# Four engines' instruction orders relaid from the first product to the third pass, with x batch 1 loaded ahead of w1

## Chip, cores and metric

The kernel runs on one core of a Trainium2 chip. The metric is the device time of one execution in microseconds, the median of several runs.

## What is computed

x is (8, 512, 256) in fp32. Two residual layers follow each other, each on the layer norm of its input:

```python
# attention over windows of W = 128 tokens, each with the window before it
qkv = ln(x) @ w_attn.T                      # q, k, v of 256; q = q / W
sim = q @ k2.T                              # k2: window before + own window
sim = where(keep, sim, 0)                   # causal, at most W back
x = x + (square(relu(sim)) @ v2) @ w_o.T
# FFN with ternary weights, h = 704
q3(w) = clip(round(w / (mean|w| + 1e-8)), -1, 1)
hidden = sigmoid(ln(x) @ q3(w1).T) * (ln(x) @ q3(w2).T)
x = x + hidden @ q3(w3).T
```

## The kernel before

One batch (512 tokens, four blocks of 128) is one pass. Every fp32 product is made of parts: an operand is split into `hi` (ScalarE copies PSUM to an fp32r tile) and `lo` (VectorE subtracts hi from the same bank), and `three` sums hi*hi, hi*lo, lo*hi. Two weights are composed at the start: `m` = wq^T wk and `wvo` = wv^T wo^T, so that attention per batch b needs z (`z_products`, from xT), u (`u_products`, from xT and wvo), `scores` (xT and z), `mask` (VectorE), `squares` (ScalarE), `at_low` (GpSimd), `attend` (at and u); its result is added to x by `add_half` or `add_attention` (VectorE), normalised into xn2, transposed to x2T, and goes through `up` (w1 and w2, six parts n = 0 to 5), `gates` (Sigmoid on ScalarE), `hidden` (VectorE), `hid_high` (ScalarE), `hid_low` (GpSimd) and `down`.

Ahead of that the ternary weights are built: `abs_sums` (ScalarE, Abs with a sum, in before's order w1, its tail, w2, its tail, then w3), `abs_sum` (TensorE), `thresholds` and `compare` (VectorE) into above and below tiles; `turn_ternary` (TensorE) transposes them into PSUM in nine fills of `FILL_BANKS`, `drain_ternary` (ScalarE) evicts each, and `copy_w3` and `copy_w12` (GpSimd) make f16 copies.

Each engine has its order written out by hand, and engines meet by counting semaphores; an instruction waits in its engine's queue with all that stands behind it. Bank order is kept by `a_drained`: `turn_of` gives the count at which a product's turn starts (`FIRST_TURNS`: XT 0 at 0, ZT 0 at 2, UV 0 at 4, XT 1 at 6, SC 0 at 8, ZT 1 at 10, YA 0 at 12, UV 1 at 14, X2T 0 at 16), and `a_take` makes TensorE wait until the same a_bank was emptied. The two a_banks are shared by z, u, scores and attend; `turn(1, XT)` uses up_bank[1], `turn(0, X2T)` uses d_bank.

SyncE issues the loads in the order of lines 241 to 252, then the other batches of x in a loop, each after the one before it has landed, then the transfers of `spread1` and `spread2`, which bring transposed 32x32 blocks (`turned1`, `turned2` by VectorE's `turn1` and `turn2`) into order for batches 3 and up (x) and 1 and up (x2). Batches 0 to 2 of xn are transposed by TensorE.

Before the loops each engine has a straight part (batch 0 and the start of batch 1), then `first_step`, then `step(2)`, then a hardware loop over `step(i)` for i = 3 to 6, `step(7)` and a tail. `step(a)` overlaps attention of batch a with `up` of batch a - 1 and `down` of batch a - 2.

## Time and profile before

| | us |
|---|---|
| median of 3 runs | 234.68 (234.67 to 236.75) |
| the profiled execution | 235.19 |
| its span | 233.2 |

The span is the part that the profiler's records cover. TensorE (PE) is busy for 97% of it, its weight loads (PEld) for 78%, VectorE (DVE) for 81%, ScalarE (ACT) for 55%, GpSimd (POOL) for 53%. The end of a matmul is modelled, so a busy TensorE is not one at its peak. An entry in square brackets in a timeline is the engine's idle time before the row and what ended it.

### The profile page before, as it was taken

Reading aid. Unit: us, or ns where it says so; the run is one execution under the profiler, and the core shown is the slowest. Engines: PE = TensorE matmul, PEld = TensorE weight load, DVE = VectorE, ACT = ScalarE, POOL = GpSimd, SP = SyncE. Lnnn points to the kernel's source line nnn. Section 1 sums busy time; section 2 is a strip of 40 time slices with the busy share of each in tenths; the row PEclk is TensorE's granted clock in tenths of the full one; section 3 lists DMA queues with packets and bytes.
Section 4 is the critical chain, followed back from the end, with each engine's and each line's share of the span. In section 5 each row is a group of like instructions: output and inputs, shape, how many; then the busy total and the mean of one; then the engine's idle time right before and its main releaser. Section 6 shows DMA issues by size and latency. Waiting matters only on the chain.

```text
span 233.2 us, 4478 instructions
## 1 busy us (share of the span) xinstructions
PE 225.9 (97%) x1434; PEld 182.5 (78%) x1434; DVE 187.9 (81%) x400; ACT 127.4 (55%) x232; POOL 122.8 (53%) x141
## 2 busy tenths in 40 slices
PE   7989998999989999999999999999999999999995
PEld 7879798887877589777987689758977798769574
DVE  2699987799897998799897989799888946584353
ACT  2575747745354654657444646546445645455461
POOL 2252974956826744378435742576435821566250
PEclk9999999999999999999999999999999999999999
DMA  6983441000406030330306030511214040200202
GB/s 196 344 281 107 166 125 60 0 4 1 90 0 167 17 74 19 74 106 3 87 1 179 0 90 0 140 40 38 52 37 143 0 93 1 90 4 0 90 0 90
DMA packets 17661, 17.54 MB, mean 75 GB/s; under 512 B 1136, under 2 KB 17392, under 8 KB 17648
## 3 DMA queue, kind: packets, MB, share of 16 engines
q1 hardware_dynamic: 17104, 16.85, 25.6%
q10 hardware_dynamic: 544, 0.52, 0.6%
q8 instruction: 7, 0.11, 0.2%
q14 instruction: 6, 0.05, 0.1%
...
## 4 chain that ended last, share of the span: by engine, by line
PE 74%; DVE 14%; DMA 4%; issue 2%; POOL 2%; ACT 1%; SPq 1%; DVEq 0%; POOLq 0%
PE up L457 31%; PE a_bank L342 26%; PE d_bank L482 15%; DMA xs<-in_L_attn_x_dram 4%; DVE xn L837 4%; DVE stats L818 2%; DVE zw_lo L843 1%; DVE above L1004 1%; DVE hid L964 1%; POOL rstd L1140 1%; DVE below L1004 1%; POOL at_lo L1162 1%; PE a_bank L482 1%; POOL hid_lo L1155 1%; DVE turned L851 1%
## 5 line engine op out<-in xcount | busy, mean ns | idle before, releaser
L1155 POOL TENSOR_TENSOR hid_lo<-hid,hid_hi 128x512 f16<-128x512 f32 x39 | 50.8, 1309 | 30.8 <-ACT hid_hi L686 30.6
L457 PE MATMUL up<-x2T_hi,w12T 128*128 128x512 f32 x176 | 54.0, 425 | 0.6 <-ACT w12T L700 0.6
L964 DVE TENSOR_TENSOR hid<-up,gate 128x512 f32<-128x512 f32 (+1 forms) x48 | 32.8, 683 | 18.7 <-ACT gate L676 17.5
L457 PE MATMUL up<-x2T_lo,w12T 128*128 128x512 f16 (+1 forms) x176 | 46.6, 383 | 0.0
L676 ACT ACTIVATE gate<-up 128x512 f32<-128x512 f32 x40 | 23.9, 597 | 35.6 <-PE up L457 35.6
L837 DVE TENSOR_SCALAR xn<-xs,mv,rstd 128x256 f32<-128x256 f32 (+1 forms) x64 | 40.2, 708 | 3.3 <-POOL rstd L1140 2.9
L457 PEld LDWEIGHTS up<-x2T_hi,w12T 128*128 128x128 f32 x176 | 31.9, 189 | 8.5 <-ACT w12T L700 0.8
L1162 POOL TENSOR_TENSOR at_lo<-sc_sq,at_hi 128x512 fp32r<-128x512 f32 (+1 forms) x16 | 19.0, 1207 | 35.5 <-ACT at_hi L668 35.4
L457 PEld LDWEIGHTS up<-x2T_lo,w12T 128*128 128x128 f16 (+1 forms) x176 | 15.8, 109 | 20.5 <-issue 11.3
L686 ACT ACTIVATE hid_hi<-hid 128x512 fp32r<-128x512 f32 x40 | 25.2, 629 | 11.8 <-DVE hid L964 11.6
L342 PE MATMUL a_bank<-zw_hi,xT_hi 128*128 128x256 f32 (+2 forms) x88 | 28.1, 319 | 1.1 <-DVE sc_pos L914 0.8
L818 DVE BATCH_NORM_STATS2 stats<-xs 128x6 f32<-128x256 f32 (+1 forms) x64 | 23.2, 411 | 5.3 <-DMA xs<-in_L_attn_x_dram 4.1
L482 PE MATMUL d_bank<-w3T,hid_hi 128*128 128x256 f32 x155 | 27.0, 293 | 0.0
L342 PE MATMUL a_bank<-zw_hi,xT_lo 128*128 128x256 f32 (+2 forms) x88 | 26.8, 305 | 0.0
L342 PE MATMUL a_bank<-zw_lo,xT_hi 128*128 128x256 f32 (+2 forms) x88 | 26.7, 304 | 0.0
L1137 POOL TENSOR_SCALAR veps<-mv 128x2 f32<-128x2 f32 (+1 forms) x25 | 7.0, 279 | 32.9 <-DVE mv L824 32.0
L482 PE MATMUL d_bank<-w3T,hid_lo 128*128 128x256 f16 x155 | 24.2, 275 | 0.0
L482 PEld LDWEIGHTS d_bank<-w3T,hid_hi 128*128 128x128 f32 x155 | 22.5, 189 | 1.6
L1140 POOL TENSOR_TENSOR rstd<-veps,neg_half 128x2 f32<-128x2 f32 (+1 forms) x25 | 21.0, 840 | 2.1
L342 PEld LDWEIGHTS a_bank<-zw_hi,xT_hi 128*128 128x128 f32 x88 | 16.6, 188 | 1.9 <-DVE sc_pos L914 1.0
L342 PE MATMUL a_bank<-u_hi,at_hi 128*128 128x256 f32 x56 | 17.2, 308 | 0.4 <-DVE zw_lo L843 0.4
L342 PEld LDWEIGHTS a_bank<-zw_hi,xT_lo 128*128 128x128 f32 x88 | 16.6, 188 | 0.6
...
## 6 DMA issues: line engine op xcount, KB each, us to landing
...
w_n<-turned SPq DMA_DIRECT2D x24, 128.0 KB, 2.7
wat<-turned SPq DMA_DIRECT2D x20, 128.0 KB, 2.7
...
```

The source lines that it names most:

```text
L342: last = pe.matmul(out_ap, l, r, start=(at == 0), stop=(at == n - 1))
L457: last = pe.matmul(up_bank[n % 2][g][:, :], w[:, k, c, :], part[:, k, :], start=(lows == 0 and k == 0), stop=(lows == 1 and k == KD - 1))
L482: last = pe.matmul(home, part[:, j * P:(j + 1) * P], w[:, n, :], start=(n == 0 and q == 0 and (j % 2 == 0 or apart)), stop=(n == NU - 1 an ...
L676: g = act.activation(gate[:, n % 2, :], up_bank[n % 2][0][:, :], ACT.Sigmoid, scale=1.0 / FFN_UP)
L686: act.activation(hid_hi[:, n, :], hid[:, n % 2, :], ACT.Copy).then_inc(hid_hi_ready, 1)
L818: dve.bn_stats(stats[:, j, :], xblk(b, j)).then_inc(stats_done, 1)
L837: dve.tensor_scalar(dst, src, mv[:, j, 0:1], rstd[:, j:j + 1], ALU.subtract, ALU.mult).then_inc(xn_ready, 1)
L964: dve.tensor_tensor(hid[rows, n % 2, :], up_bank[n % 2][1 if n < HC else 0][rows, :], gate[rows, n % 2, :], ALU.mult).then_inc(hid_ready, 1)
L1137: pool.tensor_scalar(veps[:, blocks], mv[:, blocks, 1], LN_EPS, up ** -2, ALU.add, ALU.mult)\
L1140: pool.tensor_tensor(rstd[:, blocks], veps[:, blocks], neg_half[:, blocks], ALU.pow).then_inc(rstd_ready, 1)
L1155: pool.tensor_tensor(o, i, h.bitcast(F32), ALU.subtract).then_inc(hid_lo_ready, 1)
L1162: pool.tensor_tensor(at_lo[:, h, cols], sc_sq[:, h, cols], at_hi[:, h, cols].bitcast(F32), ALU.subtract).then_inc(at_lo_ready, 1)
```

## The change

No product, eviction or copy is added or removed. SyncE's load of x batch 1 moves ahead of both loads of w1. `u_products(0)` writes up_bank[0] rather than the a_banks. `scores(0)` waits for both z lows of batch 0, `scores(1)` for the u lows of batch 1. Several helpers take a range of halves. `first_step` is dissolved on all four engines, `step(2)` on ScalarE, VectorE and GpSimd, and their calls are written out in new orders; TensorE's `step(2)` and the orders of the loop (i = 3 to 6), of `step(7)` and of the tail stay. On TensorE, `scores(1)` moves ahead of `up(0, 0)`, fills 3 to 5 ahead of `turn(0, X2T)`, the first half of u ahead of the first absolute sum, and `attend(1)` is split into halves.

The diff, cut to its core (left out: the `halves` and `chunks` arguments of the helpers, `abs_sum3(k)`, which is the body of the old w3 loop, and definitions that only moved to an earlier place, with `first_stats(b)` for the wait and the statistics of `stats_ahead`):

```diff
@@ -210,6 +210,8 @@
                 return up_bank[1][h]
             if isinstance(b, int) and (b, stage) == (0, X2T):
                 return d_bank[h]
+            if isinstance(b, int) and (b, stage) == (0, UV):
+                return up_bank[0][h]
             return a_bank[h]
 
         def xT_of(b):
@@ -244,9 +246,9 @@
             sp.dma_start(wat[:, 2 * KD:3 * KD, :], w_attn[2 * D:3 * D, :].rearrange("(c p) d -> p c d", p=P))\
               .then_inc(wv_loaded, 16)
             sp.wait_ge(x_loaded, 16)
+            sp.dma_start(xblk(1, 0, NB).rearrange("p (j d) -> p j d", j=NB), x_dram[:, 1]).then_inc(x_loaded, 16)
             sp.dma_start(w12_n[:, 0:HC, :], w1[0:HC * P, :].rearrange("(c p) d -> p c d", p=P)).then_inc(w1_loaded, 16)
             sp.dma_start(w12_n[TAIL:P, 2 * HC, :], w1[HC * P:H, :]).then_inc(w1_loaded, 16)
-            sp.dma_start(xblk(1, 0, NB).rearrange("p (j d) -> p j d", j=NB), x_dram[:, 1]).then_inc(x_loaded, 16)
             sp.dma_start(w12_n[:, HC:2 * HC, :], w2[0:HC * P, :].rearrange("(c p) d -> p c d", p=P)).then_inc(w2_loaded, 16)
             sp.dma_start(w12_n[0:TAIL, 2 * HC, :], w2[HC * P:H, :]).then_inc(w2_loaded, 16)
             sp.dma_start(w3_n[:, :, :], w3.rearrange("(c p) h -> p c h", p=P)).then_inc(w3_loaded, 16)
@@ -306,11 +308,15 @@
             def a_take(b, stage, h, need=None):
 
 
-                if isinstance(b, int) and (b, stage) in ((1, XT), (0, X2T)):
+                if isinstance(b, int) and (b, stage) in ((0, UV), (1, XT), (0, X2T)):
 
 
                     return bank_of(b, stage, h)
                 if isinstance(b, int) and (b, stage) == (0, SC):
+
+                    pe.wait_ge(a_drained, turn_of(b, ZT, B - 1) + 2)
+                    return a_bank[h]
+                if isinstance(b, int) and (b, stage) == (1, SC):
 
                     pe.wait_ge(a_drained, turn_of(b, UV, B - 1) + h + 1)
                     return a_bank[h]
...
@@ -532,48 +539,48 @@
             compose(up_bank[0][1], lambda c: wat[:, 2 * KD + c, :], lambda c: woT[:, c, :])
             pe.wait_ge(comp_done, 1)
             z_products(0)
+            pe.wait_ge(comp_done, 2)
+            u_products(0, (0,))
             abs_sum(0)
-            pe.wait_ge(comp_done, 2)
-            u_products(0)
+            u_products(0, (1,))
             turn(1, XT, xn1, xn1_ready)
+            scores(0)
             abs_sum(1)
-            scores(0)
             z_products(1)
             pe.wait_ge(consts_ready, 3)
             pe.wait_ge(ternary_ready, 2)
-            turn_ternary((0, 1))
+            turn_ternary((0,))
+            abs_sum(2)
+            turn_ternary((1,))
             attend(0)
-            abs_sum(2)
-            u_products(1)
             pe.wait_ge(ternary_ready, 4)
             turn_ternary((2,))
+            u_products(1)
+            pe.wait_ge(tails_ready, 2)
+            turn_ternary(range(3, len(FILLS12)))
             pe.wait_ge(total_ready, 3)
             turn(0, X2T, xn2, xn2_ready)
-            pe.wait_ge(tails_ready, 2)
-            turn_ternary(range(3, len(FILLS12)))
-
-            def first_step():
-
-                up(0, 0)
-                scores(1)
-                up(0, 1)
-
-                pe.wait_ge(ternary_ready, 6)
-                pe.wait_ge(below3_ready, 2)
-                turn_ternary((len(FILLS12), len(FILLS12) + 1))
-                up(0, 2)
-                turn_ternary((len(FILLS12) + 2,))
-                attend(1)
-                up(0, 3)
-
-                pe.wait_ge(prep_drained, N_FILLS)
-                pe.wait_ge(xn1_ready, 3 * NB)
-                for k in range(KD):
-                    for j in range(NB):
-                        last = pe.transpose(d_bank[k][:, j * P:(j + 1) * P], xn1[:, j, k * P:(k + 1) * P], ident[:, :])
-                    last.then_inc(xT2_full, 1)
-                up(0, 4)
-                up(0, 5)
+            scores(1)
+            up(0, 0)
+            up(0, 1)
+            attend(1, (0,))
+
+            pe.wait_ge(ternary_ready, 6)
+            pe.wait_ge(below3_ready, 2)
+            turn_ternary((len(FILLS12), len(FILLS12) + 1))
+            up(0, 2)
+            turn_ternary((len(FILLS12) + 2,))
+            attend(1, (1,))
+            up(0, 3)
+
+            pe.wait_ge(prep_drained, N_FILLS)
+            pe.wait_ge(xn1_ready, 3 * NB)
+            for k in range(KD):
+                for j in range(NB):
+                    last = pe.transpose(d_bank[k][:, j * P:(j + 1) * P], xn1[:, j, k * P:(k + 1) * P], ident[:, :])
+                last.then_inc(xT2_full, 1)
+            up(0, 4)
+            up(0, 5)
 
             def step(a):
 
...
@@ -717,60 +728,54 @@
             act.wait_ge(comp_full, 2)
             act.activation(woT[:, :, :].rearrange("p k d -> p (k d)"), d_bank[1][:, :], ACT.Copy).then_inc(wo_turned, 1)
             x_high(0)
+            act.wait_ge(comp_full, 3)
+            act.activation(wvo_hi, up_bank[0][1][:, :].rearrange("p (k d) -> p k d", k=KD), ACT.Copy).then_inc(comp_hi, 1)
+            z_high(0, (0,))
             act.wait_ge(part_zeroed, 1)
             act.wait_ge(w1_loaded, 32)
             abs_sums(0, 0, HC, slice(0, P))
-            act.wait_ge(comp_full, 3)
-            act.activation(wvo_hi, up_bank[0][1][:, :].rearrange("p (k d) -> p k d", k=KD), ACT.Copy).then_inc(comp_hi, 1)
             abs_sums(1, 2 * HC, 1, slice(TAIL, P))
-            z_high(0)
+            z_high(0, (1,))
             act.wait_ge(w2_loaded, 32)
             abs_sums(PS, HC, HC, slice(0, P))
-            u_high(0, (0,))
+            u_high(0)
+            x_high(1)
             abs_sums(PS + 1, 2 * HC, 1, slice(0, TAIL))
-            u_high(0, (1,))
-            x_high(1)
+            act.wait_ge(w3_loaded, 16)
+            abs_sum3(0)
             squares(0, 0)
+            abs_sum3(1)
+            z_high(1, (0,))
             squares(0, 1)
-            z_high(1)
-            drain_ternary((0, 1))
-            act.wait_ge(w3_loaded, 16)
-            for k in range(KD):
-                act.activation(above3[:, k, 0:H], w3_n[:, k, :], ACT.Abs, accum_out=abs_part[:, 2 * PS + k:2 * PS + k + 1])\
-                   .then_inc(part_ready, 1)
-            u_high(1)
-            drain_ternary((2,))
-            x2_high(0)
-            drain_ternary(range(3, len(FILLS12)))
-
-            def first_step():
-                gates(0, 0)
-                hid_high(0, 0)
-                squares(1, 0)
-                squares(1, 1)
-                gates(0, 1)
-                hid_high(0, 1)
-                drain_ternary((len(FILLS12), len(FILLS12) + 1))
-                gates(0, 2)
-                hid_high(0, 2)
-                drain_ternary((len(FILLS12) + 2,))
-                gates(0, 3)
-                x2nd_high()
-                hid_high(0, 3)
-                gates(0, 4)
-                gates(0, 5)
-
-            def step(a, ahead, first=False):
+            z_high(1, (1,))
+            drain_ternary((0,))
+            u_high(1, (0,))
+            drain_ternary((1, 2))
+            u_high(1, (1,))
+            drain_ternary((3, 4))
+            x2_high(0, (0,))
+            drain_ternary((5,))
+            x2_high(0, (1,))
+            squares(1, 0)
+            gates(0, 0)
+            gates(0, 1)
+            squares(1, 1)
+            hid_high(0, 0)
+            drain_ternary((len(FILLS12),))
+            gates(0, 2)
+            hid_high(0, 1)
+            drain_ternary((len(FILLS12) + 1, len(FILLS12) + 2))
+            gates(0, 3)
+            x2nd_high()
+            gates(0, 4)
+            hid_high(0, 2)
+
+            def step(a, ahead):
                 f, g = a - 1, a - 2
                 z_high(a)
-                if first:
-                    hid_high(0, 4)
-                else:
-                    hid_high(g, 5)
+                hid_high(g, 5)
                 u_high(a, (0,))
                 u_high_behind_scores(a, 2)
-                if first:
-                    hid_high(g, 5)
                 tail_stack(g)
                 x2_high_landed(f)
                 u_high_behind_scores(a, 3)
@@ -792,8 +797,31 @@
                 gates(f, 5)
                 hid_high(f, 4)
 
-            first_step()
-            step(2, True, True)
+            z_high(2)
+            hid_high(0, 3)
+            u_high(2, (0,))
+            gates(0, 5)
+            hid_high(0, 4)
+            u_high_behind_scores(2, 2)
+            hid_high(0, 5)
+            x2_high_landed(1)
+            tail_stack(0)
+            u_high_behind_scores(2, 3)
+            squares(2, 0)
+            gates(1, 0)
+            squares(2, 1)
+            gates(1, 1)
+            hid_high(1, 0)
+            x_high_landed(3, 0)
+            hid_high(1, 1)
+            gates(1, 2)
+            x_high_landed(3, 1)
+            hid_high(1, 2)
+            gates(1, 3)
+            hid_high(1, 3)
+            gates(1, 4)
+            hid_high(1, 4)
+            gates(1, 5)
             with act.Fori(3, B - 1) as i:
                 step(i, True)
             step(B - 1, False)
...
@@ -981,93 +1039,63 @@
             dve.tensor_tensor(m_lo[:, :, :].rearrange("p k d -> p (k d)"), d_bank[0][:, :],
                               m_hi[:, :, :].rearrange("p k d -> p (k d)").bitcast(F32), ALU.subtract).then_inc(comp_done, 1)
             x_low(0)
-            dve.wait_ge(x_loaded, 32)
-            block_stats(1, stats1, stats1_done)
-            moments(1, stats1, stats1_done, mv1, mv1_ready)
+            stats_ahead(1)
             dve.wait_ge(comp_hi, 2)
             dve.tensor_tensor(wvo_lo, up_bank[0][1][:, :].rearrange("p (k d) -> p k d", k=KD), wvo_hi.bitcast(F32),
                               ALU.subtract).then_inc(comp_done, 1)
-
...
-
             z_low(0, (0,))
+            normalise(1, mv1, rstd1, rstd1_ready, 3, xn1, xn1_ready)
             thresholds(0, slice(TAIL, P))
             z_low(0, (1,))
-            normalise(1, mv1, rstd1, rstd1_ready, 3, xn1, xn1_ready)
-            u_low(0, (0,))
             dve.wait_ge(thr_ready, 4)
             compare(above12[:, 0:HC, :], w12_n[:, 0:HC, :], thr, 0, ALU.is_gt)
-            u_low(0, (1,))
+            u_low(0)
             x_low(1)
             dve.wait_ge(caps_ready, 4)
             mask(0, 0)
             thresholds(1, slice(0, TAIL))
+            compare(below12[:, 0:HC, :], w12_n[:, 0:HC, :], nthr, 0, ALU.is_lt)
             mask(0, 1)
-            compare(below12[:, 0:HC, :], w12_n[:, 0:HC, :], nthr, 0, ALU.is_lt)
             dve.wait_ge(thr_ready, 8)
             compare(above12[:, HC:2 * HC, :], w12_n[:, HC:2 * HC, :], thr, 1, ALU.is_gt)
-            z_low(1, (0,))
+            z_low(1)
             compare(below12[:, HC:2 * HC, :], w12_n[:, HC:2 * HC, :], nthr, 1, ALU.is_lt)
-            z_low(1, (1,))
-            add_attention(0)
+            add_half(0, 0)
+            half_stats(0, 0)
+            add_half(0, 1)
+            half_moments(0, 0)
+            half_stats(0, 1)
+            half_moments(0, 1)
             thresholds(2)
-            normalise(0, mv2, rstd2, rstd2_ready, 1, xn2, xn2_ready, (0, 1))
-            normalise(0, mv2, rstd2, rstd2_ready, 2, xn2, xn2_ready, (2, 3))
+            norm2(0, 0, False)
+            norm2(0, 1, False)
             u_low(1)
+            first_stats(2)
             x2_low(0)
+            mask(1, 0)
+            mask(1, 1)
+            moments(2, stats1, stats1_done, mv1, mv1_ready)
             dve.wait_ge(thr_ready, 10)
             compare(above3[:, :, 0:H], w3_n[:, :, :], thr, 2, ALU.is_gt)
             compare(above3[:, :, H:H3], w3_n[:, :, HC * P:H], thr, 2, ALU.is_gt)
-
...
-
-            def first_step():
-                hidden(0, 0)
-                mask(1, 0)
-                mask(1, 1)
-                stats_ahead(2)
-                hidden(0, 1)
-                norm1(2, False)
-                hidden(0, 2)
-                add_attention(1)
-                hidden(0, 3)
-                x2nd_low()
-                norm2(1, 0)
-                norm2(1, 1)
-                hidden(0, 4)
-
-            def step(a, ahead, first=False):
+            hidden(0, 0)
+            norm1(2, False)
+            add_half(1, 0)
+            hidden(0, 1)
+            half_stats(1, 0)
+            add_half(1, 1)
+            half_moments(1, 0)
+            half_stats(1, 1)
+            hidden(0, 2)
+            half_moments(1, 1)
+            hidden(0, 3)
+            x2nd_low()
+            norm2(1, 0)
+            norm2(1, 1)
+
+            def step(a, ahead):
                 f, g = a - 1, a - 2
-                if first:
-                    z_low(a, (0,))
-                    turn2(1)
-                    hidden(0, 5)
-                    z_low(a, (1,))
-                else:
-                    z_low(a)
+                z_low(a)
                 if ahead:
                     stats_ahead(a + 1)
                 u_low(a, (0,))
@@ -1105,8 +1133,41 @@
                     turn2(a)
                 hidden(f, 5)
 
-            first_step()
-            step(2, True, True)
+            z_low(2, (0,))
+            turn2(1)
+            z_low(2, (1,))
+            first_stats(3)
+            hidden(0, 4)
+            moments(3, stats1, stats1_done, mv1, mv1_ready)
+            hidden(0, 5)
+            u_low(2, (0,))
+            u_low_behind_scores(2, 2)
+            mask_block(2, 2)
+            norm1(3, True, (0, 1))
+            x2_low_landed(1)
+            norm1(3, True, (2, 3))
+            mask(2, 0)
+            turn1(3)
+            u_low_behind_scores(2, 3)
+            mask_block(2, 3)
+            hidden(1, 0)
+            add_ffn(0)
+            hidden(1, 1)
+            add_half(2, 0)
+            half_stats(2, 0)
+            add_half(2, 1)
+            half_moments(2, 0)
+            half_stats(2, 1)
+            x_low_landed(3, 0)
+            half_moments(2, 1)
+            hidden(1, 2)
+            norm2(2, 0)
+            x_low_landed(3, 1)
+            hidden(1, 3)
+            norm2(2, 1)
+            hidden(1, 4)
+            turn2(2)
+            hidden(1, 5)
             with dve.Fori(3, B - 1) as i:
                 step(i, True)
             step(B - 1, False)
...
@@ -1196,37 +1269,35 @@
             pool.tensor_scalar(below3[:, :, H:H3], w3_n[:, :, HC * P:H], nthr[:, 2:3], None, ALU.is_lt)\
                 .then_inc(below3_ready, 1)
             pool.tensor_scalar(below3[:, :, 0:H], w3_n[:, :, :], nthr[:, 2:3], None, ALU.is_lt).then_inc(below3_ready, 1)
-
...
-
-            def first_step():
-                hid_low(0, 0)
-                at_low(1)
-                inv_std1(2)
-                hid_low(0, 1)
-
-                pool.wait_ge(prep_drained, N_FILLS - 1)
-                copy_w3(0, 2)
-                copy_w3(2, 4)
-                hid_low(0, 2)
-                inv_std2(1)
-                hid_low(0, 3)
-
-                pool.wait_ge(prep_drained, N_FILLS)
-                copy_w3(4, HC)
-                copy_w12((0, 1))
-                hid_low(0, 4)
-                copy_w12(range(2, len(COPIES12)))
+            at_low(1, (0,))
+            inv_std1(2)
+            at_low(1, (1,))
+            hid_low(0, 0)
+            hid_low(0, 1)
+            inv_std2(1, (0,))
+
+            pool.wait_ge(prep_drained, N_FILLS - 1)
+            copy_w3(0, 2)
+            copy_w3(2, 4)
+
+            pool.wait_ge(prep_drained, N_FILLS)
+            copy_w3(4, HC)
+            inv_std2(1, (1,))
+            copy_w12(range(len(COPIES12)))
+            hid_low(0, 2)
+            hid_low(0, 3)
+
+            inv_std1(3)
+            hid_low(0, 4)
+            hid_low(0, 5)
+            at_low(2)
+            hid_low(1, 0)
+            inv_std2(2, (0,))
+            hid_low(1, 1)
+            inv_std2(2, (1,))
+            hid_low(1, 2)
+            hid_low(1, 3)
+            hid_low(1, 4)
 
             def step(a, ahead):
                 f, g = a - 1, a - 2
```

## Rows read from the trace of the kernel before

**Rows 1.** Page, busy us, share of the span and instructions by engine
```profile
PE 225.9 (97%) x1434; PEld 182.5 (78%) x1434; DVE 187.9 (81%) x400; ACT 127.4 (55%) x232; POOL 122.8 (53%) x141
```

**Rows 2.** Windows: length, then busy us of each engine, granted clock, DMA share, GB/s
```profile
10.00:70.00 60.00, 56.94 (x408) 49.54 (x407) 53.44 (x122) 36.10 (x70) 36.52 (x46) 1.00 0.29 91
100.00:125.00 25.00, 25.00 (x154) 19.72 (x153) 22.33 (x48) 13.95 (x26) 13.12 (x15) 1.00 0.22 55
```

**Rows 3.** The chain in order of time: start us, us, what
```profile
94.58 3.59 PE up L457 x16
```

**Rows 4.** Waits of TensorE up to 75 us: total, times, longest
```profile
PE a_bank L342 <- DVE zw_lo L843: 1.6, 4, 1.0
...
PE a_bank L342 <- DVE sc_pos L914: 0.8, 1, 0.8
PE up L457 <- ACT w12T L700: 0.6, 1, 0.6
```

**Rows 5.** Timeline of TensorE: start us, us, engine, line, operation, tiles [idle before]
```profile
13.87 0.28 PE L513 MATMUL d_bank<-abs_part,ones 128*128 128x2 f32 x2
15.13 0.36 PE L342 MATMUL a_bank<-zw_hi,x2T_hi 128*128 128x256 f32 x1 [0.99 <-DVE zw_lo L843]
15.33 0.28 PE L342 MATMUL a_bank<-zw_lo,x2T_hi 128*128 128x256 f32 x1
...
18.10 1.04 PE L333 MATMUL up<-ident,xn 128*128 128x128 f32 x8
...
32.69 1.49 PE L333 MATMUL d_bank<-ident,xn 128*128 128x128 f32 x8
...
35.90 1.20 PE L457 MATMUL up<-x2T_hi,w12T 128*128 128x512 f32 x4 [0.60 <-ACT w12T L700]
...
60.52 0.50 PE L342 MATMUL a_bank<-zw_hi,xT_hi 128*128 128x512 f32 x1 [0.24 <-DVE zw_lo L843]
...
66.28 0.44 PE L342 MATMUL a_bank<-zw_hi,xT_hi 128*128 128x384 f32 x1 [0.83 <-DVE sc_pos L914]
...
68.83 1.09 PE L457 MATMUL up<-x2T_hi,w12T 128*128 128x512 f32 x4
```

**Rows 6.** Timeline of VectorE, the same columns
```profile
11.88 1.41 DVE L818 BATCH_NORM_STATS2 stats<-xs 128x6 f32<-128x256 f32 x4 [1.03 <-DMA xs<-in_L_attn_x_dram]
...
16.43 1.55 DVE L837 TENSOR_SCALAR xn<-xs,mv,rstd 128x256 f32<-128x256 f32 x4
...
18.50 0.95 DVE L1004 TENSOR_SCALAR above<-w_n,thr 128x1280 bf16<-128x1280 f32 x1
...
21.16 0.67 DVE L929 SCALAR_TENSOR_TENSOR sc_pos<-a_bank,cap 128x512 f32<-128x512 f32 x1
...
22.23 0.56 DVE L929 SCALAR_TENSOR_TENSOR sc_pos<-a_bank,cap 128x384 f32<-128x384 f32 x1
...
23.50 1.92 DVE L1004 TENSOR_SCALAR above<-w_n,thr 128x1280 bf16<-128x1280 f32 x1
...
45.21 2.93 DVE L837 TENSOR_SCALAR xn<-xs,mv,rstd 128x256 f32<-128x256 f32 x4 [1.12 <-POOL rstd L1140]
...
53.81 3.24 DVE L837 TENSOR_SCALAR xn<-xs,mv,rstd 128x256 f32<-128x256 f32 x4
...
58.06 1.23 DVE L851 STREAM_TRANSPOSE turned<-xn 128x1024 f32<-128x1024 f32 x1
```

**Rows 7.** Timeline of ScalarE, the same columns
```profile
10.59 1.27 ACT L706 ACTIVATE above<-w_n 128x1280 bf16<-128x1280 f32 x1 [0.58 <-DMA w_n<-in_L_ffn_w_dram]
```

**Rows 8.** Timeline of GpSimd, then the page's DMA issues (count, KB, us to landing)
```profile
33.17 3.90 POOL L1198 TENSOR_SCALAR below<-w_n,nthr 128x1408 bf16<-128x1408 f32 x1
...
55.22 1.55 POOL L1210 CAST w12T<-w12T 128x512 f16<-128x512 f32 x2
...
59.53 2.09 POOL L1210 CAST w12T<-w12T 128x512 f16<-128x512 f32 x4
...
w_n<-turned SPq DMA_DIRECT2D x24, 128.0 KB, 2.7
```

More of the change, by code:

```diff
@@ L344, in three, with z_products @@
                 return last
-            def z_products(b):
+            def z_products(b, halves=range(KD)):
                 x_hi, x_lo = xT_of(b)
@@ L351, in z_products @@
                     pe.wait_ge(x_lo_ready, (b - 1) * KD)
-                for m in range(KD):
+                for m in halves:
                     bk = a_take(b, ZT, m, need=XT if isinstance(b, int) and b < 2 else None)
@@ L356, in z_products, with u_products @@
                                      for k in range(KD)]).then_inc(a_full, 1)
[L358 removed]
+            def u_products(b, halves=range(2)):
                 x_hi, x_lo = xT_of(b)
[L360 removed]
+                for h in halves:
                     bk = a_take(b, UV, h)
@@ L367, in u_products, with scores @@
                     last.then_inc(a_full, 1)
-            def scores(b):
+            def scores(b, halves=range(2)):
                 x_hi, x_lo = xT_of(b)
-                for h, parts in enumerate(([(0, 0, 0), (1, P, 2 * P)], [(3, 2 * P, 0), (2, 2 * P, 2 * P)])):
+                for h in halves:
+                    parts = ([(0, 0, 0), (1, P, 2 * P)], [(3, 2 * P, 0), (2, 2 * P, 2 * P)])[h]
                     bk = a_take(b, SC, h, need=ZT)
@@ L412, in _, with attend @@
                   (3, 3): (1, P), (2, 2): (1, 2 * P), (2, 3): (1, 3 * P)}
-            def attend(b):
-                for h in range(2):
+            def attend(b, halves=range(2)):
+                for h in halves:
                     bk = a_take(b, YA, h, need=UV)
@@ L1155, in hid_low, with at_low @@
                 pool.tensor_tensor(o, i, h.bitcast(F32), ALU.subtract).then_inc(hid_lo_ready, 1)
-            def at_low(b):
-                for h in range(2):
+            def at_low(b, halves=range(2)):
+                for h in halves:
                     cols = slice(0, 512) if h == 0 else slice(P, 512)
```

90 lines of the change are left out of this document (45 added, 45 removed).

## The prediction

> **What bounds the kernel now.** The page's table of engines comes first [rows 1]: TensorE is busy for 97% of the span, VectorE for 81%. That average mixes stages, so the windows come next [rows 2]: in a stretch of the steady loop TensorE is busy for all of its 25 us, between 10 and 70 us for 56.94 of 60. The chain of waits in order of time says the same [rows 3]: from 66 us to the last pass it holds TensorE alone (one of its pieces is shown), while ahead of that it goes from the load of the second x batch through VectorE, ScalarE and GpSimd. The granted clock is 1.00 in both windows, the 2.4 GHz level, so the clock is no part of the account. Nothing that the change does reaches the loop's own work. Whatever it brings is time at which TensorE waits before the first FFN product of batch 1, `up(1, 0)`, which starts at 68.83 us [rows 5]; after that every microsecond gained stays gained, and no more can be had.
>
> How much waiting is that? The waits view of TensorE up to 75 us has, besides the start, 1.6 us on `z_lo`/`wvo_lo`, 0.8 on `sc_pos` and 0.6 on `w12T` [rows 4], 3.0 us in six waits. The ends of matmuls are modelled: a 256-column matmul is shown with 0.28 us while the next begins about 0.12 later, so each wait is some 0.16 longer in truth, 1.0 us together. The timeline adds one that is no idle time at all: the eight transposes of `turn(0, X2T)` take 1.49 us where the same eight of `turn(1, XT)` take 1.04 [rows 5], 0.45 us of waiting for `xn2`. Sum: 3.0 + 1.0 + 0.4 = **4.4 us**, the most that this change can bring.
>
> **The change, part by part.** The number of instructions of each kind stays (the same products, evictions, masks and copies; three helpers only get an argument for halves), so the sum consists of waits alone.
>
> *The x load ahead of w1.* SyncE issues it two places earlier. In the kernel before, it lands where VectorE's wait of 1.03 us ends, at 11.88 us; w1 had landed at 10.59, where ScalarE's wait ends [rows 6, 7]. So the 64 KB tail of w1 and the 512 KB of x took 1.29 us of transfer together, and at that rate the 704 KB of both w1 pieces take 1.6. Without them ahead, x lands near 10.3 us, and w1 near 11.9, since the bytes ahead of the pair are the same. VectorE has finished the first `x_low` at 10.85 (11.88 less 1.03) and can go on at once: 1.03 us. w1 is now wanted by ScalarE only behind `z_high(0, (0,))`, which ends near 13.2, so its later landing is covered by 1.3 us.
>
> *u between z and the first absolute sum.* TensorE ran `abs_sum(0)` at 13.87 and the first u at 15.13 [rows 5], waiting for `wvo_lo`. ScalarE's `wvo_hi` now comes before the 1.27 us pass over w1 [rows 7] and VectorE's `wvo_lo` follows its moments, near 12.7 + 0.66 = 13.4; TensorE arrives at 13.9. u half 0 goes to an empty up bank, so it waits for no `z_lo`. This wait, 0.99 shown and 1.1 in truth, goes. What hides it is 0.5 us thick.
>
> *Where that stall goes: VectorE.* `z_products(1)` needs its a_bank, which `mask(0, 0)` and `mask(0, 1)` empty. Between 11.88 and the start of `mask(0, 0)` at 21.16 VectorE does exactly what it has to do in the new order too: 9.3 us [rows 6]. From 10.85 on that gives 20.1, and 0.4 more, as `normalise(1)` now follows `z_low(0, (0,))` directly and GpSimd's rstd is not there yet. So the mask runs from 20.5 to 21.2. TensorE, which saved 1.1, has `scores(0)` and `abs_sum(1)` done by 20.7 and waits 0.55 us. `mask(0, 1)` now comes behind `thresholds(1)` and a compare: it ended 1.63 us after the start of `mask(0, 0)` before (22.23 + 0.56 - 21.16), and with the compare's 0.9 ends near 23.0 now, where TensorE's first half of z (1.4 us from 21.25 on) ends at 22.7: 0.3 more. New waits: **0.9 us**. Queued behind them is everything of TensorE. The first part thus brings 1.1 - 0.9, and 0.7 more from the two waits at `attend(0)` (1.6 in the waits view [rows 4] less the 0.99 above and 0.24 at 60.52 [rows 5] leaves 0.4 shown, 0.7 with the hidden part): VectorE's z lows are earlier by the 0.6 to 1.0 us it gained, and `turn_ternary((1,))` lies in front. 0.9 us by the end of `attend(0)`.
>
> *Ternary fills, `turn(0, X2T)`, `scores(1)`, `up(0, 0)`.* Fills 3 to 5 now precede the turn. They took the time from the turn's end at 34.1 (32.69 + 1.49, less an overlap) to the wait that ends at 35.90 with 0.60 shown, so 1.1 us of TensorE's work comes in front of `xn2`, and `scores(1)` (24 matmuls, 2.8 us) comes between turn and `up(0, 0)`, which waited for ScalarE's last fill eviction until 35.90. Both waits, 0.45 and 0.6 + 0.16, go: 1.2 us. ScalarE's own order has `squares(1, 0)` before `gates(0, 0)`, so the table load for Sigmoid starts later; `gates(0, 0)` ends about 1 us before `up(0, 2)` asks for it. After this the sum stands at 2.1 us.
>
> *The second pass.* Two waits on VectorE's `z_lo` and `sc_pos` lie here (at 60.52 and 66.28 [rows 5]): 0.24 and 0.83 shown, 1.4 us with the hidden part. In the new list VectorE has dropped some of what stood in front of them: `mask_block(2, 2)` comes before the first deal of `norm1(3)` instead of behind it, and `hidden(0, 4)` and `hidden(0, 5)` lie behind both halves of `z_low`. 1.4 us.
>
> Sum: 0.9 + 1.2 + 1.4 = 3.5 us. Each first matmul behind a hand-over may cost about 0.1; I take 3.4. Against the profiled execution: its span of 233.2 becomes 229.8, and with the 2.0 us outside the span its 235.19 becomes 231.8. Its time lies 0.5 over the median of the three runs, so the forecast in terms of the median is 234.68 - 3.4 = **231.3 us**.
>
> **What VectorE has to carry.** It is busy for 53.44 of the 60 us from 10 to 70 [rows 2], and it must finish the same work 3.4 us earlier. Of its 6.6 us of idle time there, 3.2 remain. The unsure price is that of `xn`: four blocks took 1.55 us at 16.43, but 2.93 at 45.21 and 3.24 at 53.81, while GpSimd copied w3T and w12T [rows 6, 8]; the compare at 23.50 took 1.92 against 0.95 for its like. Bounds for the four calls of this form that the change moves (`norm1(2)`, `norm2(1)` and two compares): 1.5 and 0.9 each if GpSimd is quiet, 3.2 and 1.9 if not. I take the upper ones, as all are again beside GpSimd's work; were they free, VectorE would be 3 us more ahead and my sum the same, since TensorE is the bound.
>
> The Trainium skill ("SBUF — State Buffer", section "Who interferes with whom") says that a VectorE instruction in a two-port mode and a GpSimd one exclude each other for the whole length of whichever came first. By it an `xn` would wait for whole copies of 0.5 to 0.8 us, and the trace agrees in size with 0.8 us per `xn` at 53.81.
>
> **Rivals.**
> *VectorE becomes the bound (26%).* Two chains, worked forward. First, `norm2(1)` starts 2.1 us earlier than its 53.81 and takes 3.2: 54.9; a z low and the transpose of 1.23 [rows 6]: 56.7; four transfers, 2.6 to issue and 2.7 to land [rows 8]: 62.0; ScalarE 1.2 and `x2_low_landed(1)` 1.3: 64.5. TensorE wants it at 68.83 - 3.5 = 65.3: a margin of 0.8. Second, from 64.5 on: two deals 0.9, `mask(2, 0)` 0.6, `turn1(3)` 1.2, which now stands in front, u low and `mask_block(2, 3)` 0.7, squares 1.0, `at_low` 1.1: 70.0, where `attend(2)` wants its second half at 65.3 + 3.5 + 1.1 = 69.9. So from there each microsecond by which VectorE is late is lost. With two of its moved calls dearer by 1 us each the time is 231.3 + 2.0 = **233.3**; with one, 232.3. For it speaks that VectorE has little idle time left, against it that I priced the contended forms already.
> *The x load lands no earlier (7%).* If transfers in flight share the engines rather than follow each other, x still comes at 11.9; 1.0 us is lost: **232.3**. Against it: w1, issued first, came 1.3 us before x.
> *Slower: GpSimd's string of copies (5%).* All six pieces of `copy_w12` now stand in one string ahead of `hid_low(0, 2)`; before, two stood ahead of `hid_low(0, 4)` and four behind it. They took 1.55 for two and 2.09 for four [rows 8], 3.6 us in all. `hidden(0, 4)` waits for that `hid_low`, with 1.5 us to spare by the same forward working. If copies go as slowly as the 3.90 us compare of 1408 columns, 1.4 us for 512, the string is 8.5 and the loss 8.5 - 3.6 - 1.5 = 3.4: 234.7, the gain gone. At 1.8 per copy the string is 10.8, the loss 5.7 and the kernel over 1% slower, **237.0**; that is the point from which it decides. No copy in the trace took more than 0.8.
>
> **How the numbers follow.** My forecast has 62%, the three rivals 26, 7 and 5. The range goes from 230.2 (all 4.4 us, no new wait) to 233.4, which takes in the late x load and the VectorE case up to its price. About 1% (2.3 us) is what a measurement can tell from no change: faster than 232.3 has 65% (the forecast, and a little of the rivals), within 1% has 30%, slower 5%.
>
> **What would show it.** In the changed kernel's profile: VectorE's stats of batch 1 with no wait for the DMA; no gap between `abs_sum(0)` and u; new gaps of 0.55 and 0.3 us at `z_products(1)`, released by VectorE; `turn(0, X2T)` near 1.04; no idle before `up(0, 0)`; `up(1, 0)` at about 65.4 instead of 68.83; from there the same lengths as before. The forecast is wrong if `up(1, 0)` comes after 66.5, and the wait in front of it then names the step; or if a gap appears behind `up(1, 0)`, where I allow none.

## The result, and where the time went

| | us |
|---|---|
| before, median | 234.70 |
| after, median of 5 runs | 232.62 (232.44 to 233.05) |
| ratio | 0.9897, 95% interval 0.9871 to 0.9922 |
| span of the profiled execution, before and after | 233.2, 230.8 |

The forecast was 231.3, the range 230.2 to 233.4. The spans differ by 2.4 us where 3.4 was forecast; the medians by 2.1.

The timeline of TensorE after the change, in the places of [rows 5] (same columns):

```profile
14.02 0.28 PE L348 MATMUL up<-zw_hi,x2T_hi 128*128 128x256 f32 x1
...
18.21 0.39 PE L348 MATMUL a_bank<-zw_hi,x2T_hi 128*128 128x256 f32 x1
...
21.15 0.28 PE L520 MATMUL d_bank<-abs_part,ones 128*128 128x2 f32 x2
22.00 0.50 PE L348 MATMUL a_bank<-xT_hi,m_hi 128*128 128x512 f32 x1 [0.57 <-DVE sc_pos L957]
...
37.09 1.17 PE L464 MATMUL up<-x2T_hi,w12T 128*128 128x512 f32 x4
...
65.42 1.08 PE L464 MATMUL up<-x2T_hi,w12T 128*128 128x512 f32 x4
...
83.04 0.39 PE L348 MATMUL a_bank<-zw_hi,xT_hi 128*128 128x256 f32 x1 [0.29 <-DVE zw_lo L871]
...
92.03 1.10 PE L464 MATMUL up<-x2T_hi,w12T 128*128 128x512 f32 x4
```

u starts right behind z (14.02). No wait is left directly before `up(0, 0)` at 37.09, nor in the second pass. The waits view up to 75 us keeps one line besides the start, where [rows 4] had three:

```profile
PE a_bank L348 <- DVE sc_pos L957: 0.6, 1, 0.6
```

`up(1, 0)` comes at 65.42, 3.4 us ahead of its 68.83. But the next pass gives a part back. `up(2, 0)` starts at 92.03 against 94.42 before: 26.61 us after `up(1, 0)` where it took 25.59. So 3.4 - 1.0 = 2.4 us, the difference of the spans. The loss is behind `z_products(3)`, where TensorE waits for VectorE: 0.55 us at 83.04 (0.29 of it shown) and nearly 0.4 at 89.47, with 0.1 in small pieces. VectorE's timeline shows what was slow:

```profile
10.93 1.40 DVE L846 BATCH_NORM_STATS2 stats<-xs 128x6 f32<-128x256 f32 x4
...
14.37 2.26 DVE L865 TENSOR_SCALAR xn<-xs,mv,rstd 128x256 f32<-128x256 f32 x4 [0.21 <-POOL rstd L1201]
...
21.26 0.68 DVE L957 SCALAR_TENSOR_TENSOR sc_pos<-a_bank,cap 128x512 f32<-128x512 f32 x1
...
77.01 2.82 DVE L865 TENSOR_SCALAR xn<-xs,mv,rstd 128x256 f32<-128x256 f32 x2
79.65 0.70 DVE L992 TENSOR_TENSOR hid<-up,gate 128x512 f32<-128x512 f32 x1
...
82.29 1.29 DVE L871 TENSOR_TENSOR zw_lo<-a_bank,zw_hi 128x512 fp32r<-128x512 f32 x2
```

Two `xn` (the normalised rows) of `norm2(2, 1)` take 2.82 us, and four of batch 1, at 14.37, take 2.26 where they took 1.55 before [rows 6]. GpSimd's timeline shows what ran beside them, memsets and selects of the caps (the limits that `mask` applies) the first time and two `hid_low` in a row the second:

```profile
14.29 0.53 POOL L1248 MEMSET cap<- 128x512 f32 x1
14.75 0.42 POOL L1249 MEMSET cap<- 128x384 f32 x1
...
76.94 2.59 POOL L1216 TENSOR_TENSOR hid_lo<-hid,hid_hi 128x512 f16<-128x512 f32 x2
```

In the kernel before, the same two `xn` had one `hid_low` beside them and took 1.85 us:

```profile
80.29 1.85 DVE L837 TENSOR_SCALAR xn<-xs,mv,rstd 128x256 f32<-128x256 f32 x2
```

```profile
80.22 1.29 POOL L1155 TENSOR_TENSOR hid_lo<-hid,hid_hi 128x512 f16<-128x512 f32 x1
```

### The profile page after: what moved, and what is told of

Same layout as the page of the kernel before. It is cut to its first block, busy times and chain, and to the rows that moved or that the text cites. A ratio compares the mean times of both kernels' runs of the same rounds, so it can differ in the third digit from the quotient of the medians.

```text
span 230.8 us, 4478 instructions
## 1 busy us (share of the span) xinstructions
PE 225.7 (98%) x1434; PEld 182.8 (79%) x1434; DVE 188.0 (81%) x400; ACT 126.2 (55%) x232; POOL 121.9 (53%) x141
## 4 chain that ended last, share of the span: by engine, by line
PE 85%; DVE 9%; issue 2%; ACT 1%; POOL 1%; ACTq 0%; DVEq 0%; POOLq 0%
PE a_bank L348 32%; PE up L464 31%; PE d_bank L489 16%; DVE xn L865 3%; PE up L525 2%; DVE stats L846 1%; DVE hid L992 1%; PE d_bank L512 1%; DVE zw_lo L871 1%; PE up L504 1%; PE a_bank L489 1%; DVE xs L998 1%; DVE xT_lo L871 1%; PE up L505 1%; DVE x2T_lo L871 1%
## 5 line engine op out<-in xcount | busy, mean ns | idle before, releaser
L865 DVE TENSOR_SCALAR xn<-xs,mv,rstd 128x256 f32<-128x256 f32 (+1 forms) x64 | 40.8, 719 | 2.6 <-POOL rstd L1201 2.3
L1223 POOL TENSOR_TENSOR at_lo<-sc_sq,at_hi 128x512 fp32r<-128x512 f32 (+1 forms) x16 | 18.4, 1162 | 40.2 <-ACT at_hi L674 40.2
```

Of the source, the lines that this page charges most:

```text
L865: dve.tensor_scalar(dst, src, mv[:, j, 0:1], rstd[:, j:j + 1], ALU.subtract, ALU.mult).then_inc(xn_ready, 1)
L1223: pool.tensor_tensor(at_lo[:, h, cols], sc_sq[:, h, cols], at_hi[:, h, cols].bitcast(F32), ALU.subtract).then_inc(at_lo_ready, 1)
```

## Experiments

All ratios are to the kernel before. Spans without a timeline are medians over all executions of a kernel. The changed kernel, measured a second time, was expected to repeat:

> The changed kernel unaltered, on the chip of this set, so that the others can be set against it: ratio 0.990 to the kernel before, as in its first measurement.

It had 232.56 us, 0.9905 (0.9892 to 0.9918), with a median span of 230.6 us.

### The loss in the third pass

```diff
             gates(1, 3)
-            hid_high(1, 3)
             gates(1, 4)
+            hid_high(1, 3)
```

> The changed kernel with one swap on ScalarE in the second pass: gates(1, 4) ahead of hid_high(1, 3), as the old order had it. Theory (collision): in the changed kernel hid_low(1, 2) and hid_low(1, 3) run back to back on GpSimd from 76.94 to 79.53 and the two xn of norm2(2, 1) take 2.82 us beside them instead of 1.85; VectorE comes 1 us late to z_low(3), and TensorE loses 0.9 us between 83 and 92. With the swap hid_low(1, 3) starts about 1 us later, the xn take 1.9, up(2, 0) starts near 91.2 instead of 92.0 and the time is 231.8. Rival (VectorE has no time left at all): TensorE reached the pass 3.3 us earlier and VectorE's string is simply full; the xn move to another wait, up(2, 0) stays at 92.0 and the time at 232.6.

231.62 us, 0.9859 (0.9838 to 0.988), about 1 us better than the changed kernel. VectorE and TensorE in its timeline:

```profile
77.04 1.86 DVE L865 TENSOR_SCALAR xn<-xs,mv,rstd 128x256 f32<-128x256 f32 x2
...
81.36 1.29 DVE L871 TENSOR_TENSOR zw_lo<-a_bank,zw_hi 128x512 fp32r<-128x512 f32 x2
```

```profile
65.45 1.08 PE L464 MATMUL up<-x2T_hi,w12T 128*128 128x512 f32 x4
...
91.13 1.08 PE L464 MATMUL up<-x2T_hi,w12T 128*128 128x512 f32 x4
```

The second `hid_low` starts at 78.45 now rather than right behind the first at about 78.2, the second `xn` takes 0.52 us, and the pass takes 25.68 us, nearly the old 25.59. The rival, that VectorE has no time left at all, falls: TensorE's arrival is the same, and VectorE keeps up.

### The collision at the start

GpSimd's two memsets and four selects of the caps moved ahead of `inv_std1(1)`:

```diff
-            inv_std1(1)
             pool.memset(cap01[:, :, :, :], BIG).then_inc(zeroed, 1)
...
+            inv_std1(1)
             pool.wait_ge(consts_ready, 1)
```

> The changed kernel with GpSimd's memsets and selects of the caps ahead of inv_std1(1), where GpSimd has been idle since 7.4 us. Theory (collision with GpSimd): the four xn of batch 1 took 2.26 us because of those memsets; without them they take 1.5, mask(0, 0) ends 0.7 earlier, the wait of 0.57 shown at z_products(1) goes to near 0, and if nothing later eats it the time is 231.9. Rival (the xn are slow for another cause, such as ScalarE or DMA traffic): xn stays at 2.2 and the time at 232.6. Second rival: the gain is made and lost again in the third pass, where VectorE is late anyway: z_products(1) 0.7 earlier, time 232.6.

232.22 us, 0.9883 (0.9865 to 0.9901).

```profile
14.53 1.39 DVE L865 TENSOR_SCALAR xn<-xs,mv,rstd 128x256 f32<-128x256 f32 x4 [0.24 <-POOL rstd L1201]
...
20.61 0.68 DVE L957 SCALAR_TENSOR_TENSOR sc_pos<-a_bank,cap 128x512 f32<-128x512 f32 x1
```

The four `xn` take 1.39 us, the mask comes 0.65 earlier, `z_products(1)` at 21.34 instead of 22.00 and `up(1, 0)` at 64.80 instead of 65.42. The gain lasts: the span is 230.2, in the profile and as the median, 0.4 us below the changed kernel's. The medians of the times also differ by 0.4 us, with intervals of the ratios that overlap, so the size is less sure than the cause. Both edits together, measured twice:

> The changed kernel with both edits that keep GpSimd away from VectorE's xn: caps written before inv_std1(1), and gates(1, 4) ahead of hid_high(1, 3). Alone they gave 232.2 and 231.6 (up(1, 0) 0.6 us earlier by the first, the loss of 0.9 in the third pass gone by the second). If the two are independent: up(1, 0) at 64.8, up(2, 0) at 90.5, 231.0 to 231.1. Rival: VectorE has no more time in the third pass, the first edit's 0.6 us is lost there: 231.6.

231.61 us, 0.9856 (0.9829 to 0.9882), and the second time

> The changed kernel with caps written before inv_std1(1) and gates(1, 4) ahead of hid_high(1, 3), once more, beside the changed kernel. In its first measurement the profile had up(2, 0) 0.6 us earlier than with the swap alone (90.50 against 91.13), the median did not (both 231.6). If the profile is right: ratio to the changed kernel 0.9935 (1.5 us); if the timing is: 0.9957 (1.0 us).

231.04 us, 0.9854 (0.9835 to 0.9873), beside 0.9905 for the changed kernel: half a per cent, 1.2 us by the ratios and 1.5 by the medians. The quotient, 0.9949, lies between the two that were named (0.9935 and 0.9957). The waits view lists no wait of TensorE between 10 and 98 us:

```profile
64.83 1.08 PE L464 MATMUL up<-x2T_hi,w12T 128*128 128x512 f32 x4
...
90.50 1.08 PE L464 MATMUL up<-x2T_hi,w12T 128*128 128x512 f32 x4
```

The spans say that the two gains add up: 230.6 for the changed kernel, 230.2 with the caps early, 229.8 with the swap, and 229.3 with both, in either measurement. The medians of the times neither confirm nor refute the last 0.5 us, as the two ratios, 0.9854 and 0.9859, lie within each other's interval. One more swap, `gates(1, 5)` ahead of `hid_high(1, 4)`:

> As the kernel with both edits, and gates(1, 5) ahead of hid_high(1, 4) too, so that hidden(1, 5) needn't wait for hid_high(1, 4) (0.17 us of VectorE's idle time at 80.11). TensorE had no wait left in the third pass, so nothing should come of it: within 0.2 us of the kernel with both edits. Rival (VectorE's lateness is carried on from pass to pass): 0.2 us or more better.

231.15 us, 0.9847 (0.9833 to 0.9861): no difference that can be told, as expected.

### What each part of the change is worth

The load of x back behind w1:

> The changed kernel with the load of x batch 1 back behind w1 and its tail. If the earlier load is worth what VectorE gained with it (its statistics of batch 1 begin at 11.01 instead of 11.88), all of VectorE's string to mask(0, 0) shifts by 0.9 us, TensorE waits 0.9 us longer at z_products(1), and the time is 233.5 (the changed kernel has 232.6). Rival: the gain was already eaten on VectorE, because xn of batch 1 (14.37 to 16.63, 2.26 us for four blocks where 1.55 were needed before) runs beside GpSimd's memsets of the caps; those follow rstd in either case, so they would collide again and the loss is still 0.9. Second rival: w1, which would land 1.3 us earlier again, gives something back on ScalarE; then 232.6 to 233.0.

233.98 us, 0.9956 (0.9938 to 0.9973), 1.4 us slower than the changed kernel. Its profiled execution lost less, span 231.4:

```profile
11.56 1.41 DVE L846 BATCH_NORM_STATS2 stats<-xs 128x6 f32<-128x256 f32 x4 [0.34 <-DMA xs<-in_L_attn_x_dram]
...
15.01 2.26 DVE L865 TENSOR_SCALAR xn<-xs,mv,rstd 128x256 f32<-128x256 f32 x4 [0.35 <-POOL rstd L1201]
```

VectorE starts 0.6 us later, and everything up to `up(1, 0)` (66.06) with it. The collision is the same 2.26 us. Over its nine executions the median span is 231.5, 0.9 us above the changed kernel's 230.6 and near the 1.0 that the forecast gave to this load. The other 0.5 us of the 1.4 lies outside the spans, and no run shows its cause.

u of batch 0 in the a_banks:

```diff
-            if isinstance(b, int) and (b, stage) == (0, UV):
-                return up_bank[0][h]
```

(and `a_take` for it as in the kernel before)

> The changed kernel with u of batch 0 in the two a_banks again, everything else in the new order. The second half of u then needs z_low(0, 1), which ends at 18.16 in the changed kernel, while its first matmul was at 15.58: 2.6 us later. TensorE had waits of 0.1 + 0.8 + 0.3 us between there and the end of z_products(1) that would absorb up to 1.2. If the up banks carry the first part: 232.6 + 1.4 to 2.6 = 234.0 to 235.2. If the banks are a detail and the order alone counts: 232.6.

235.75 us, 1.0027 (1.0009 to 1.0045): with the old banks the new orders gain nothing on the old kernel.

```profile
17.98 0.58 PE L342 MATMUL a_bank<-zw_hi,x2T_hi 128*128 128x256 f32 x1 [2.13 <-DVE zw_lo L865]
18.35 0.41 PE L342 MATMUL a_bank<-zw_lo,x2T_hi 128*128 128x256 f32 x1
18.57 0.41 PE L342 MATMUL a_bank<-zw_hi,x2T_lo 128*128 128x256 f32 x1
...
68.57 1.08 PE L458 MATMUL up<-x2T_hi,w12T 128*128 128x512 f32 x4
```

TensorE waits 2.13 us, and then its matmuls begin 0.21 us apart instead of 0.12, at a lower clock (see the last section). The two put `up(1, 0)` 3.1 us later. The clock is not always lower: in five of the twelve executions the mean granted clock stays at 0.998 or more, and there the span is 232.9, 2.3 us above the changed kernel's, and the time 234.9, as in the kernel before. In the other seven it is 0.991 to 0.993 and the span 234.0 to 234.2. So the banks are worth 2.3 us by themselves.

The load alone, in the kernel before:

```diff
+            sp.dma_start(xblk(1, 0, NB)..., x_dram[:, 1]).then_inc(x_loaded, 16)
             sp.dma_start(w12_n[:, 0:HC, :], ...).then_inc(w1_loaded, 16)
             sp.dma_start(w12_n[TAIL:P, 2 * HC, :], ...).then_inc(w1_loaded, 16)
-            sp.dma_start(xblk(1, 0, NB)..., x_dram[:, 1]).then_inc(x_loaded, 16)
```

> The kernel before with one edit: the load of x batch 1 ahead of w1. Its chain of waits goes through this load, so if the chain is taken at its word VectorE is 0.7 to 1.0 us earlier from its statistics on and the time is 234.0. Rival: the earlier load only pays together with the new orders, because in the old order ScalarE runs its pass over w1 (now landing 1.3 us later, near 11.9) ahead of wvo_hi: wvo_hi then begins near 13.1 instead of 11.86, wvo_lo at 13.8 as before or later, and the time is 234.7 or up to 235.7.

235.89 us, 1.0046 (1.0021 to 1.0071), the rival. The profiled execution is one of the three slowest of its twelve (237.83 us, see the last section); the waits below come before the point at which its clock falls. ScalarE, VectorE and TensorE:

```profile
12.41 1.27 ACT L706 ACTIVATE above<-w_n 128x1280 bf16<-128x1280 f32 x1 [2.08 <-DMA w_n<-in_L_ffn_w_dram]
```

```profile
14.29 0.69 DVE L988 TENSOR_TENSOR zw_lo<-up,zw_hi 128x512 fp32r<-128x512 f32 x1 [1.29 <-ACT zw_hi L724]
```

```profile
16.28 0.36 PE L342 MATMUL a_bank<-zw_hi,x2T_hi 128*128 128x256 f32 x1 [1.06 <-DVE zw_lo L843]
```

VectorE has its statistics early (at 11.08, without a wait for the DMA) and then waits 1.29 us for `wvo_hi`, which stands behind the pass over w1 on ScalarE. TensorE has the old wait before u, and 0.51 us more before `abs_sum(0)`, which needs that pass. So w1 lands at 12.41 and not at the 11.9 of the forecast; in the changed kernel ScalarE asks for it at 13.33 and doesn't wait.

The new middle part alone, in the kernel before: TensorE's order, and ScalarE's evictions of fills 3 to 5 ahead of `x2_high(0)` (left out: `scores(1)` waits for the u lows, as in the change):

```diff
             turn_ternary((2,))
+            pe.wait_ge(tails_ready, 2)
+            turn_ternary(range(3, len(FILLS12)))
             pe.wait_ge(total_ready, 3)
             turn(0, X2T, xn2, xn2_ready)
-            pe.wait_ge(tails_ready, 2)
-            turn_ternary(range(3, len(FILLS12)))
...
+                scores(1)
                 up(0, 0)
-                scores(1)
...
-            drain_ternary((2,))
+            drain_ternary(range(2, len(FILLS12)))
             x2_high(0)
-            drain_ternary(range(3, len(FILLS12)))
```

> The kernel before with the new middle part on TensorE alone: fills 3 to 5 ahead of turn(0, X2T), scores(1) ahead of up(0, 0) (waiting for the u lows of batch 1), and ScalarE's evictions of the fills ahead of x2_high(0). Theory: the waits of 0.45 us in the turn and of 0.76 before up(0, 0) go, 1.2 us; TensorE keeps what it gains since the waits of the second pass are set by VectorE only partly: 233.5 to 234.0. Rival (VectorE decides when the second pass ends): the gain turns into longer waits at z_lo and sc_pos there, up(1, 0) stays at 68.8 and the time at 234.7.

236.72 us, 1.0071 (1.0044 to 1.0098), worse than either theory. The two waits in the turn and before `up(0, 0)` are gone, and a new one stands later:

```profile
46.38 0.23 PE L497 MATMUL d_bank<-ident_bf,above 128*128 128x128 bf16 x1 [1.71 <-ACT w3T L700]
```

Fill 8 needs the eviction of fill 6, and ScalarE has `hid_high(0, 1)` in front of it, which waits for `hidden(0, 1)`. The new ScalarE order has the eviction first. That this is what removes the wait follows from the two lists; a run with that move alone was not made.

The new front with the old second pass:

> The changed kernel up to the end of batch 0's up products, then the old orders of ScalarE, VectorE and GpSimd for the whole second pass. The forecast had 1.4 us from the first half of this pass (the two waits of the old order), the trace showed 1.7 us there, less 0.9 lost behind its second half. If both are due to the orders of this pass: up(1, 0) at 67.1 instead of 65.4, no loss in the third pass, time 232.6 + 1.7 - 0.9 = 233.4. Rival (TensorE arriving 1.7 us earlier makes the old order's waits longer, as VectorE is no earlier): up(1, 0) at 68 or later and 234 or more. Second rival (the second pass is good whatever its order, once VectorE has norm2(1) early): up(1, 0) at 65.4 to 65.8, no loss behind, 231.8.

235.41 us, 1.0011 (0.9993 to 1.0029): no faster than the kernel before.

```profile
58.30 0.39 PE L348 MATMUL a_bank<-zw_hi,xT_hi 128*128 128x256 f32 x1 [1.03 <-DVE zw_lo L871]
...
60.62 0.50 PE L348 MATMUL a_bank<-zw_hi,xT_hi 128*128 128x512 f32 x1 [0.64 <-DVE zw_lo L871]
...
66.38 0.44 PE L348 MATMUL a_bank<-zw_hi,xT_hi 128*128 128x384 f32 x1 [0.83 <-DVE sc_pos L942]
...
68.93 1.09 PE L464 MATMUL up<-x2T_hi,w12T 128*128 128x512 f32 x4
```

What the front had gained comes back as waits of 1.03, 0.64 and 0.83 us for VectorE, and `up(1, 0)` is at the old 68.9. The counterpart, old front and new second pass:

> The kernel before up to the end of batch 0's up products, then the new orders of the second pass on ScalarE, VectorE and GpSimd; the counterpart of the kernel that had the new front and the old second pass and was no faster than the kernel before. If the second pass needs its new order and an early norm2(1) both (VectorE's string is the bound over the whole stretch): the two waits of 0.24 and 0.83 us become shorter by what the order saves, hidden(0, 4) and the dealt xn behind them, up(1, 0) near 67.4 and 233.3. If each part only works with the other: up(1, 0) at 68.8 and 234.7. A loss of up to 0.9 behind up(1, 0) can come in both cases, as hid_low(1, 2) and (1, 3) run together again.

237.27 us, 1.012 (1.0095 to 1.0144), slower. In three of the six executions the mean granted clock is 0.993; the other three, the profiled one among them, have 236.7 to 236.9 us. TensorE, VectorE and GpSimd:

```profile
69.00 1.20 PE L457 MATMUL up<-x2T_hi,w12T 128*128 128x512 f32 x4 [0.99 <-DVE x2T_lo L909]
```

```profile
66.03 1.81 DVE L859 TENSOR_SCALAR xn<-xs,mv,rstd 128x256 f32<-128x256 f32 x2 [2.66 <-POOL rstd L1198]
...
80.93 2.81 DVE L859 TENSOR_SCALAR xn<-xs,mv,rstd 128x256 f32<-128x256 f32 x2
```

```profile
61.31 1.29 POOL L1213 TENSOR_TENSOR hid_lo<-hid,hid_hi 128x512 f16<-128x512 f32 x1 [4.73 <-ACT hid_hi L686]
62.55 2.06 POOL L1268 CAST w12T<-w12T 128x512 f16<-128x512 f32 x4
...
80.87 2.59 POOL L1213 TENSOR_TENSOR hid_lo<-hid,hid_hi 128x512 f16<-128x512 f32 x2
```

Here `hid_low(0, 4)` comes late, and four copies stand behind it and ahead of `inv_std1(3)`. VectorE waits 2.66 us for that rstd, and the x2 lows stand behind it. The two old waits of the second pass are gone, but these eat what they gave, and `up(1, 0)` is 0.2 us later than before. The other 1.3 us of the span (234.7 against 233.2) lie behind `up(1, 0)`: 0.6 where `attend(2)` waits for `at_low`, and 0.8 where the collision of two `hid_low` with two `xn` comes back (2.81 us at 80.93). The new front has all six copies done earlier.

## The forecast, step by step

**The bound, right.** 4.4 us were to be had, all before `up(1, 0)`, and no way of TensorE after it got shorter.

**The x load, right.** The statistics begin without a wait (10.93 for a forecast 10.85). Undone, this part costs 0.9 us of span at the median for a forecast 1.03. In the profile it is 0.6, as VectorE waits only 0.34 us for x in that execution.

**u and the masks.** The 1.1 us wait went. The new waits at `z_products(1)` were forecast as 0.55 and 0.3; the profile has 0.8 (0.57 shown, 21.22 to 22.00) and about 0.2, and one of 0.25 before `scores(0)` at 18.21 that I hadn't. The mis-sized term is VectorE's 9.3 us up to `mask(0, 0)`: I took the four `xn` with their old 1.55 us and they took 2.26. The wait grew by less than the 0.7 us, since TensorE was late too: it has `abs_sum(1)` done at 21.2 and not by 20.7. Of that 0.2 is a slip in the forecast, as `scores(0)` ended at 22.03 before and 1.1 less is 20.9. So the end of `attend(0)` moved by 0.3 us, from 29.16 to 28.85, or 0.5 like for like, as `abs_sum(2)` of 0.2 now lies ahead of it, and not by 0.9; the kernel with early caps shows that the `xn` are the cause.

**Middle part, right.** No wait in the turn or before `up(0, 0)`. By the end of `scores(1)` and `up(0, 0)` TensorE is 1.7 us ahead (39.03 against 40.70) for a forecast 2.1, the difference being what the masks kept.

**Second pass, right in its first half.** `z_products(2)` to `up(1, 0)` takes 13.2 us instead of 14.9, 1.7 for a forecast 1.4. It makes up for most of what the front fell short, so that `up(1, 0)` is where I had it, 65.42 for 65.3, partly by luck.

**The step that failed** is "from there the same lengths as before". A gap behind `up(1, 0)` was the forecast's own sign of being wrong, and it is there; the total stayed in the range all the same. The forecast's rival, VectorE as the bound, had the right mechanism, and its price for one dearer call, 1 us, is what was lost, but at another place: I looked at the mask chain of `attend(2)`, where 0.1 us shows at most, and not at the second half, where ScalarE's earlier `hid_high(1, 3)` puts two `hid_low` beside `norm2(2, 1)`. That cost 1.0 us and is all that the total lacks: 3.4 forecast, 2.4 measured.

By the rule of the Trainium skill ("SBUF — State Buffer", section "Who interferes with whom"), a VectorE instruction in a two-port mode waits until a GpSimd instruction that came first has ended. The trace agrees: the two `xn` take 1.54 and 1.49 us, each about one `hid_low` of 1.3 and some more, where a free one takes about 0.4, and with one `hid_low` moved off, the second `xn` takes 0.52. At the start, where memsets and selects lie beside the four `xn`, it fits in kind. What the runs show by themselves is that GpSimd's instructions beside an `xn` make it longer; that the shared ports are the reason is the page's account, which no run here tests apart.

**Rivals.** x no earlier: false. GpSimd's string of copies: the six took 3.95 us for my 3.6 and nobody waited for them. Rather the old place of four of them, behind a late `hid_low(0, 4)`, costs time with the new second pass; how much of the 1.2% of that kernel it makes was not tried by itself.

**What was not forecast at all** is how little each part does by itself. I added 0.9, 1.2 and 1.4 us as if they were separate. The front without the second pass has nothing to show (1.0011); the load alone, the middle alone and the second pass alone are all slower. The sum held only with every list changed.

## What to carry to other kernels

A wait removed from the bounding engine is a gain only as far as the engine that feeds it keeps up; try a part of a new order alone before you price it alone. When an order is moved on one engine, write VectorE's normalisations and GpSimd's elementwise instructions side by side for the whole stretch, also behind the last place that was meant to change; here one such collision cost 0.4 to 0.6 us of the span and the other about 1 us, and moving one ScalarE instruction by one place gave that 1 us back.

## What the runs showed beyond that

A long wait of TensorE near the start can cost twice. In the profile of the kernel with only the load moved, TensorE is busy for 0.71 us of the 2 from 14 to 16 us, and then the granted clock falls from 1.00 to 0.50 (1.2 GHz) and comes back (windows, the columns of [rows 2]):

```profile
14.00:16.00 2.00, 0.71 (x4) 0.30 (x2) 1.25 (x2) 1.93 (x6) 1.93 (x5) 1.00 1.04 361
16.00:18.00 2.00, 1.72 (x10) 1.75 (x11) 1.84 (x9) 1.29 (x2) 1.59 (x5) 0.73 0.23 73
18.00:20.00 2.00, 2.00 (x12) 2.00 (x11) 1.64 (x5) 0.99 (x3) 0.00 (x0) 0.50 0.46 143
20.00:22.00 2.00, 2.00 (x18) 2.00 (x18) 1.25 (x3) 1.08 (x3) 0.00 (x0) 0.91 0.36 128
```

In it, as in the kernel with u in the a_banks, 256-column matmuls begin 0.21 us apart instead of 0.12 for about 3 us, which costs 1.1 to 1.4 us on top of the wait itself (12 and 15 of them, 0.09 us each). The profiled execution of the kernel before has a wait of 1.1 us at this place and keeps its clock.

The mean granted clock of every execution is on record, and it tells the two kinds apart. With u in the a_banks seven of twelve executions have 0.991 to 0.993, with the load alone three of twelve (237.70 to 238.12 us, the others 235.46 to 236.86), with the new second pass alone three of six. In every other kernel of this document each execution has 0.998 or more. For u in the a_banks the spans of the two kinds differ by 1.2 us, as the matmuls say. So this explains the scatter of the kernel with the load alone, but not that of the one with x late (233.23 to 234.69 us), whose nine executions all have 0.999 or more. Without this the load alone has 235.8 us, still more than the 235.2 of the kernel before beside it. Why the same kernel loses its clock in some executions and not in others isn't known.
